# Five of eight shared-expert groups computed per tile inside the attention, with x1 kept on chip

### What does this kernel compute?

```python
x = x + attention(layernorm(x), ctx, mask) @ Wo.T + bo          # this is x1 in the kernel
xf = layernorm(x)
scores = sigmoid(xf @ gate_weight.T)                             # 32 experts
topk_idx = best 6 experts of the best 4 of 8 groups, by scores + bias
tw = 2.5 * scores[topk_idx] / sum(scores[topk_idx])
routed = sum over chosen e of tw[e] * (silu(xf @ gate_e.T) * (xf @ up_e.T)) @ down_e.T
sh = silu(xf @ shared_gate_w.T) * (xf @ shared_up_w.T)           # 256 wide
out = x + routed + sh @ shared_down_w.T
```

### What does the change do?

For tiles 0 to 19 (groups 0 to 4) the shared expert is done tile by tile in the attention's pipeline: gate and up into score bank 0, down into score bank 1, between VectorE's readings of the scores' first half and the next tile's scores. The hidden values are made as `0.5 * (tanh(g/2) + 1) * g * u` with ScalarE's Tanh in place of Silu, and written to the tile's place in `store`. Groups 5 to 7 stay behind the attention, with the hidden values in `store` too. x1 is no longer stored to HBM: it lies in a ring of slots, in the space of the last eight experts' down weights and of `vbd`; those weights are loaded when groups 5 and 6 are done. The count of chosen experts starts earlier, its PSUM tiles move to other banks, and half of the stores of zero tails move from GpSimd's queue to ScalarE's.

```diff
+SE = 5
+TS = SE * B
+NX = NT - B - TS
...
-    x1d = nc.dram_tensor("x1d", (B * S, D), fp32, kind="Internal").ap()
...
+        x1w = wdn[:, (E - NX) * D:]
...
+        gate_ps = sc_ps[:, 0, 0:SI]
+        up_ps = sc_ps[:, 0, SI:2 * SI]
+        dn_ps = sc_ps[:, 1, 0:D]
+        sy_ps = [bank[0], bank[2]]
...
-        TAILS = [0, 4, 16, E]
+        TAILS = [0, 4, 16, 20, 24, 28, E]
... SyncE
-            def st_x1(t, m, s):
-                need(sp, "x1", t)
-                sp.dma_start(x1d[s * P + m * S:s * P + m * S + P, :], x1[:, m % 2, :]).then_inc(x1_st[m % 2], 16)
...
-            need(sp, "yaddr", 0, 5)
...
-            for j in range(RX):
+            for j in range(4):
                 ld_tile(j)
+            need(sp, "yaddr", 0, 5)
+            for j in range(4, RX):
+                ld_tile(j)
+            for s in range(SE, SB - 1):
+                need(sp, "base", s - SE, 2)
+                ld_down(E - NX + 4 * (s - SE))
... ScalarE, at lag 5
+            def half_tanh(t, m, s):
+                if t < TS:
+                    need(a, "up_ps", t)
+                    a.activation(store[:, t * D:(t + 1) * D], gate_ps, ACT.Tanh, scale=0.5).then_inc(S_["th"], 1)
... TensorE
             def qk(t, m, s):
                 need(pe, "qT", t)
                 freed(pe, "score_sub", t, 1)
+                if 0 <= t - 5 < TS:
+                    need(pe, "hidt", t - 5, 2)
+                if 0 <= t - 6 < TS:
+                    need(pe, "sbase", t - 6)
...
+                need(pe, "score_sub0", t + 4)
+                for g in range(2):
+                    for h in range(2):
+                        for k in range(KT):
+                            last = mm((gate_ps, up_ps)[g][:, h * P:(h + 1) * P],
+                                      wsgu[:, k, g * SI + h * P:g * SI + (h + 1) * P],
+                                      store[:, t * D + k * P:t * D + (k + 1) * P], start=k == 0, stop=k == KT - 1)
+                last.then_inc(S_["up_ps"], 1)
+
+            def dn(t, m, s):
+                if t >= TS:
+                    return
+                need(pe, "hidt", t, 2)
+                need(pe, "score_sub0", t + 5)
+                for k in range(KT):
+                    last = mm(dn_ps, store[:, t * D + k * P:t * D + (k + 1) * P], wsdn[:, k, :], start=k == 0,
+                              stop=k == KT - 1)
+                last.then_inc(S_["dn_ps"], 1)
...
                 at_tile(tile, 3, tr_x2)
+                at_tile(tile, 4, up)
+                at_tile(tile, 5, dn)
+                at_tile(tile, 3, s_early)
+                at_tile(tile, 4, count_early)
                 at_tile(tile, 1, pv(0))
...
-            for s in range(SB + 1):
-                if 0 < s < SB:
-                    for h in range(2):
-                        s_up(s, h)
...
+            for s in range(SE + 1, SB + 1):
+                if s < SB:
+                    s_up(s, 0)
+                if s == SE + 2:
+                    lay_table()
+                if s < SB:
+                    s_up(s, 1)
+                s_down(s - 1)
... VectorE
             def residual(t, m, s):
                 need(v, "y_ps", t)
-                stored(v, x1_st, m, s)
-                tt(x1[:, m % 2, :], y_ps, store[:, bass.ds(t * D, D)], ALU.add).then_inc(S_["x1"], 1)
+                if 4 <= t < TS + 4:
+                    need(v, "sbase", t - 4)
+                tt(x1_at(t), y_ps, store[:, bass.ds(t * D, D)], ALU.add).then_inc(S_["x1"], 1)
...
+                    if i == 0:
+                        need(v, "th", t)
+                        v.scalar_tensor_tensor(mine, mine, 1.0, gate_ps, ALU.add, ALU.mult).then_inc(S_["hidt"], 1)
+                    else:
+                        v.wait_ge(S_["hidt"], 2 * t + 1)
+                        v.scalar_tensor_tensor(mine, mine, 0.5, up_ps, ALU.mult, ALU.mult).then_inc(S_["hidt"], 1)
...
+            def add_shared(t, m, s):
+                if t < TS:
+                    need(v, "dn_ps", t)
+                    tt(store[:, t * D:(t + 1) * D], dn_ps, x1_at(t), ALU.add).then_inc(S_["sbase"], 1)
...
                 at_tile(tile, 3, residual)
                 at_tile(tile, 3, x1_stats)
                 at_tile(tile, 5, chosen_scores)
+                at_tile(tile, 5, gated(0))
+                at_tile(tile, 6, add_shared)
+                at_tile(tile, 5, gated(1))
```

More of the change, by code:

```diff
@@ L197, in build, with x1_at, x1_pair @@
         assert at <= WORK
-        xn, xnT, qT, o, oT, x1, probs, pT, rowb, wq_sb, wo_sb, wg_sb, kbd, vbd, maskb, repb = att
+        xn, xnT, qT, o, oT, _, probs, pT, rowb, wq_sb, wo_sb, wg_sb, kbd, vbd, maskb, repb = att
+        vbf = vbd.rearrange("p b c j n -> p b (c j n)")
+        def x1_at(t):
+            if t >= NT - B:
+                return vbf[:, t - (NT - B), 0:D]
+            slot = t % 4 if t < TS else t - TS
+            return x1w[:, slot * D:(slot + 1) * D]
+        def x1_pair(t):
+            if t >= NT - B:
+                return vbf[:, t - (NT - B):t - (NT - B) + 2, 0:D]
+            return x1w[:, (t - TS) * D:(t - TS + 2) * D].rearrange("p (b d) -> p b d", b=2)
         maskb, repb = maskb[0:C, :].bitcast(bf16), repb[0:C, :].bitcast(bf16)
@@ L254, in build @@
                      "gap mean1_ready norm1_ready tmp_ready var1_ready rstd1_ready "
-                     "xn xT_ps xnT q_ps qT scores score_max0 score_max1 score_sub probs pT_ps0 pT_ps1 pT_ps2 pT0 pT1 pT2 pv o_rcp o "
+                     "xn xT_ps xnT q_ps qT scores score_max0 score_max1 score_sub0 score_sub probs pT_ps0 pT_ps1 pT_ps2 pT0 pT1 pT2 pv o_rcp o "
                      "oT_ps oT y_ps x1 stats2 mv2 var2 rstd2 xn2 x2T_ps xn2T logits gate_exp "
@@ L280, in freed, with stored @@
             eng.wait_ge(S_[name], (t - (ring - 1)) * per)
[L282 to L288, removed]
+        def stored(eng, m, s):
+            if s:
+                eng.wait_ge(scat[m], s * 16 * TOPK)
         def read_out(eng, name, t, ahead):
@@ L313, in store_tails @@
             for r in starts:
-                eng.dma_start(rows[bass.ds(r, P), :], padrow[:, :]).then_inc(tails_st[part], 16)
+                eng.dma_start(rows[bass.ds(r, P), :], padrow[:, :]).then_inc(tails_st[min(part, 2)], 16)
         LEAD, LAG = 1, 6
@@ L374, in ld_experts @@
                         sp.wait_ge(S_["bo_parts"], 9)
-                    e0 = 4 * t - 2 * E
-                    sp.dma_start(wdn[:, e0 * D:(e0 + 4) * D].rearrange("p (e n) -> p e n", e=4),
-                                 edn[e0:e0 + 4].rearrange("e p n -> p e n")).then_inc(S_["ld_edn"], 16)
-            def st_x1(t, m, s):
-                need(sp, "x1", t)
-                sp.dma_start(x1d[s * P + m * S:s * P + m * S + P, :], x1[:, m % 2, :]).then_inc(x1_st[m % 2], 16)
+                    ld_down(4 * t - 2 * E)
             def step(tile):
-                at_tile(tile, 0, st_x1)
                 at_tile(tile, 0, ld_experts)
             over_tiles(step)
[L388 to L397, removed]
             store_tails(sp, mybir.EngineType.SP, 0)
@@ L406, in _ @@
             store_tails(sp, mybir.EngineType.SP, 1)
-            for s in range(2, SB):
-                ld_x1s(s)
             sp.wait_ge(S_["table"], 2)
-            need(sp, "yaddr", 0, 5)
             for q in range(3):
-                sp.wait_ge(tails_st[q], 16 * (TAILS[q + 1] - TAILS[q] + (q == 0)))
+                sp.wait_ge(tails_st[q], 16 * ((5, 12, 16)[q]))
             for one in scat:
@@ L589, in step @@
                 at_tile(tile, 4, ev_x2T)
+                at_tile(tile, 5, half_tanh)
                 at_tile(tile, -1, norm1)
@@ L596, in _ @@
             over_tiles(step)
-            for s in range(SB):
+            for s in range(SE, SB):
                 for h in range(2):
[L600 to L603, removed]
+                    a.wait_ge(S_["sg_ps"], 2 * (s - SE) + h + 1)
+                    if s > SE:
+                        a.wait_ge(S_["shh"], 4 * (s - SE - 1) + 2 * h + 2)
+                    a.activation(shg[:, h, :], ps8[2 * h], ACT.Tanh, scale=0.5).then_inc(S_["shg"], 1)
+                    if s < SE + 2:
+                        store_tails(a, mybir.EngineType.Activation, 2 + 2 * (s - SE) + h)
+            for one in scat:
+                a.wait_ge(one, 16 * TOPK * NT // 4)
+            a.wait_ge(S_["ld_egu"], 16 * (E // 2))
             a.wait_ge(S_["table"], 2)
@@ L632, in ev_ye @@
                 if i == 0:
-                    need(a, "base", SB - 1, 2)
+                    need(a, "base", SB - 1 - SE, 2)
                 if i >= YP:
@@ L781, in rank, with up, s_up @@
                 mm(rk_ps, onesb[:, :], selcum[:, :], start=False, stop=True).then_inc(S_["rank"], 1)
-            def s_up(s, h):
+            def up(t, m, s):
+                if t >= TS:
+                    return
+                if t == 0:
+                    pe.wait_ge(S_["ld_s"], 32)
+                need(pe, "score_sub0", t + 4)
[7 more added lines that the diff above has]
+            def dn(t, m, s):
```

(85 more changed lines are left out.)

63 lines of the change are left out of this document (29 added, 34 removed).

### Where does the old version spend its time?

How to read it: one execution, slowest core, us unless ns; L and a number is a source line. 1 busy time by engine, 2 the same in 40 slices (tenths; PEclk the granted TensorE clock), 3 DMA queues, 4 the chain that set the end, 5 groups by cost and what they waited for, 6 DMA issues and landing times.

```text
span 884.4 us, 17944 instructions
## 1 busy us (share of the span) xinstructions
PE 766.3 (87%) x5472; PEld 652.0 (74%) x5472; DVE 508.8 (58%) x1556; ACT 391.3 (44%) x822; POOL 549.0 (62%) x827
## 2 busy tenths in 40 slices
PE   3699988999989898659997999999899999899880
PEld 2488777777877777325557999988788889798870
DVE  4757776666767667323443232665556657556564
ACT  0255445444545444011112666655555646446540
POOL 0204888888888878884000003788778778787775
PEclk9799989888889898669998999999999999999995
DMA  9113444444444322438221556778788788778763
GB/s 290 41 40 118 138 138 142 143 153 143 137 138 141 122 88 88 144 107 304 65 73 57 169 167 200 234 234 247 219 244 258 230 232 258 234 228 240 233 208 95
DMA packets 120224, 149.02 MB, mean 169 GB/s; under 512 B 17265, under 2 KB 106741, under 8 KB 120002
## 3 DMA queue, kind: packets, MB, share of 16 engines
q1 hardware_dynamic: 99416, 94.33, 34.1%
q0 software_dynamic: 19200, 52.45, 19.5%
q10 hardware_dynamic: 1514, 1.09, 0.5%
HBM read 80.56 MB, written 67.26 MB: 167 GB/s over the span
## 4 chain that ended last, share of the span: by engine, by line
PE 41%; POOL 29%; issue 14%; DVE 5%; another core or an unknown queue 4%; DMA 2%; ACT 2%; SPq 1%; ACTq 1%; DVEq 1%; POOLq 0%
POOL rows L483 19%; PE sc_ps L894 17%; PE bank L904 8%; POOL firsts L474 7%; PE sc_ps L789 6%; PE sc_ps L878 4%; PE bank L800 3%; POOL rstd L490 2%; DVE work L1315 1%; DMA wdn<-in_gate_b 1%; ACT work L628 1%; POOL work L515 1%; DMA work<-rows 1%; DVE firsts L926 1%
## 5 line engine op out<-in xcount | busy, mean ns | idle before, releaser
L894 PE MATMUL sc_ps<-work 128*128 128x128 f32 x1792 | 226.0, 280 | 8.4 <-DVE work L1334 3.6
L894 PEld LDWEIGHTS sc_ps<-work 128*128 128x128 f32 x1792 | 214.8, 196 | 11.7 <-issue 6.6
L515 POOL DMA_INDIRECT work<-yrows,dest x192 | 186.2, 970 | 37.6 <-issue 15.6
L483 POOL DMA_INDIRECT rows<-work,dest x192 | 187.8, 978 | 32.3 <-issue 31.9
L474 POOL MEMSET work<- 128x304 f32 x192 | 76.0, 396 | 169.6 <-DMA yrows<-work 138.0
L1289 DVE TENSOR_TENSOR work<-work,sc_ps 128x256 f32<-128x256 f32 x112 | 47.0, 419 | 152.6 <-issue 82.7
L904 PE MATMUL bank<-wdn,work 128*128 x448 | 118.1, 386 | 15.0 <-issue 9.5
L904 PEld LDWEIGHTS bank<-wdn,work 128*128 128x128 f32 x448 | 76.9, 192 | 24.5 <-issue 18.5
L615 ACT ACTIVATE work<-sc_ps 128x256 f32<-128x256 f32 x112 | 42.8, 382 | 102.7 <-PE sc_ps L894 59.6
L637 ACT ACTIVATE work<-bank 128x512 f32<-128x512 f32 x112 | 66.8, 597 | 43.0 <-PE bank L904 24.3
L1315 DVE SCALAR_TENSOR_TENSOR work<-work 128x256 f32<-128x256 f32 x160 | 76.9, 480 | 10.2 <-DMA work<-yrows,dest 6.8
(11 more groups left out here) (164 smaller groups left out, 1110.8 us busy)
## 6 DMA issues: line engine op xcount, KB each, us to landing
work<-rows SPq DMA_DIRECT2D x224, 128.0 KB
yrows<-work SPq DMA_DIRECT2D x224, 128.0 KB
wgu<-in_egu SPq DMA_DIRECT2D x16, 512.0 KB
store<-in_x SPq DMA_DIRECT2D x8, 512.0 KB, 10.2
x1d<-work SPq DMA_DIRECT2D x32, 128.0 KB
wdn<-in_edn SPq DMA_DIRECT2D x8, 512.0 KB
work<-x1d SPq DMA_DIRECT2D x8, 512.0 KB, 3.7
out<-work SPq DMA_DIRECT2D x32, 128.0 KB
```

Source lines behind the costliest of these rows:

```text
L483: pool.indirect_dma_start(rows[:, :], bass.IndirectOffsetOnAxis(ap=dest[:, t, k:k + 1], axis=0), rowb[:, m, :], None).then_inc(scat[m], 16)
L515: pool.indirect_dma_start(yg[:, g % RG, :], None, yrows[0:n * P, :], bass.IndirectOffsetOnAxis(ap=dest[:, t, k:k + 1], axis=0)).then_inc(l ...
L894: last = mm(ps8[2 + m % 2][:, (2 * w + g) * P:(2 * w + g + 1) * P], wst[w][m % 2][:, k * 2 * I + g * I:k * 2 * I + (g + 1) * I], xeT[:, m ...
```

### What were the times without the change?

| | |
|---|---|
| median of three runs | 882.97 us |
| the profiled execution's own time | 886.06 us |
| its span in the profile | 884.4 us |
| mean granted TensorE clock | 0.909 |
| TensorE (PE) busy | 766.3 us, 87% |
| VectorE (DVE) busy | 508.8 us, 58% |
| ScalarE (ACT) busy | 391.3 us, 44% |
| GpSimd (POOL) busy | 549.0 us, 62% |
| moved by DMA | 149.02 MB |

### What happened to the run time?

Change in run time: -3.4%.

The changed kernel takes 852.26 us (median of 10 runs, 848.22 to 859.02), the kernel before 883.04 us beside it (10 runs, 878.89 to 888.66). The ratio is 0.9656, with a 95% interval of 0.9619 to 0.9692, so 30.8 us are gone. The profiled execution took 855.46 us, its span is 853.7 us.

A forecast was written before the change was run, and what follows sets the result against it. It took GpSimd to bound attention tiles before, TensorE at about 11.0 us after, and TensorE alone to set the end behind the attention. 883 - 46 + 22 = 859 us, between 840 and 882.

The forecast's parts named there:

- five of eight groups: Behind the attention: five groups of gate-up and down matmuls, 10.3 us each, leave TensorE's run, 51.6 us off the path.
- new period of about 11.0 us: In the attention: TensorE replaces GpSimd as the bound, at about 11.0 us for a tile, 1.1 us above before.
- the period before: In the attention before the change: GpSimd sets a tile's period, about 9.9 us, ten tiles in 100 us.
- 22 us for twenty tiles: In the attention: the longer tile period gives back 22 us over the twenty tiles that take in matmuls.
- the clock down as an estimate: In the attention: TensorE needs 11.5 us for a tile at the present clock, an estimated 10.6 at 1.00.
- The allowance for new waiting behind the attention: Behind the attention: 5 us of new waiting while three remaining groups, 31 us, hide schedule, table and loads; 46 us go.
- The strongest way to the other side: In the attention: scores wait for gating, a tile takes 12.4 us, 893 us in all; slower by over 1% had 0.11.
- The forecast's two terms: Whole kernel: 46 us less behind the attention and 22 us more from twenty longer attention tiles.

The follow-up runs named there:

- second profile: The changed kernel itself, unaltered, profiled again on the chip of the last three experiments: 851.12 us, 0.9649 of the kernel before.
- nothing per tile: Changed kernel without the shared expert's per-tile matmuls, Tanh, gating, add and their waits for tiles 0 to 19: 818.18 us, 0.9435 of the kernel before.

### Why was the prediction right, and where its terms were off?

The forecast was faster, at 859 us with a range of 840 to 882; measured were 852.26 us. The main cause of the outcome is the one that it named: five of eight groups, 51.6 us of gate-up and down matmuls, left a stretch in which TensorE alone set the end, and that stretch, from the counts of the regions (the end of the attention) to the first expert matmul, fell from 92.0 to 50.9 us (48.1 in a second profile, on another chip). The attention took the same matmuls in, and its end came 17.0 us later (9.8 in the second profile), not 51.6.

The forecast had a new period of about 11.0 us for a tile of the attention, with TensorE as the bound. That holds. GpSimd makes one reciprocal deviation, `rstd`, for each tile; in the changed kernel these follow each other by 10.6 to 11.3 us where tiles carry the work, and TensorE is busy for 147.51 of 150 us at a granted clock of 1.00:

```profile
191.60 0.57 POOL rstd L495
...
202.44 0.57 POOL rstd L495
...
213.62 0.57 POOL rstd L495
...
224.75 0.57 POOL rstd L495
```

With the moved matmuls alone, without the other per-tile operations, TensorE was busy for all of 150 us and a tile took 10.58 us, on a chip that runs the kernel before in 869.8 us.

What the prediction got wrong there is the period before. It took it as 9.9 us, bounded by GpSimd alone, though GpSimd's 83.35 us busy and 10.1 of issue leave 6.5 of the 100 us open. The same rows of the kernel before stand 10.6 and 9.5 us apart:

```profile
198.87 0.57 POOL rstd L490
...
209.46 0.57 POOL rstd L490
...
218.99 0.58 POOL rstd L490
```

Only the short intervals are GpSimd's. In the longer ones, of 10.6 or 11.2 us, its small operation waits for VectorE's variance (seven such waits, 10.0 us, from 150 to 300 us), and that stands on VectorE behind an operation (`place`) that by the kernel's code needs TensorE's rank matmul and had waited 2.9 us when it started at 208.12. From the third to the twenty-second `rstd` (75.8 to 271.0 us) the mean is 10.27 us, and the changed kernel's is 11.03 us (81.0 to 290.6). Nineteen intervals cost 14.4 us, where the prediction had 22 us for twenty tiles. TensorE had slack in the shorter tiles, 9.6 us in 100 ahead of the rank matmul, and part of the added matmuls went there: that wait is gone.

The rest was paid by the clock. Before, the granted clock is a mean of 0.87 over stretches at 1.2 and at 2.4 GHz (0.50 and 1.00 in the rows below); with all matmuls per tile it is 1.00, 2.4 GHz throughout, and matmuls that did not change are faster: transposes 276 ns instead of 321, scores 315 instead of 385. The table by stretch of the kernel before shows the two levels in neighbouring tiles (us, busy us (x instructions) of PE, PEld, DVE, ACT and POOL, granted clock, DMA share, GB/s):

```profile
198.50:201.50 3.00, 3.00 (x23) 2.69 (x20) 2.03 (x6) 1.15 (x3) 2.62 (x6) 0.50 0.39 145
202.00:214.00 12.00, 11.77 (x105) 9.99 (x104) 8.36 (x33) 5.38 (x12) 9.73 (x16) 1.00 0.40 134
215.50:221.50 6.00, 4.73 (x34) 3.75 (x35) 3.12 (x14) 2.70 (x8) 5.39 (x9) 0.50 0.56 175
```

TensorE had waited 1.79 us ahead of the rank matmul at 196.64 and 1.96 us ahead of the one at 216.77. The clock and the slack belong together in this trace: from 120 to 270 us TensorE waits ahead of every second rank matmul, seven times, and the clock falls to 0.50 seven times, each time during such a wait or within 2 us behind it; the tile that follows is a long one. In the changed kernel neither the wait nor the fall occurs in these 150 us. That filling the waits is what keeps the clock up was not tested by itself. The prediction had put the clock down as an estimate, 10.6 us at full clock against 11.5 (from its own rows, 8.9 x 0.88 + 2.6, it would be 10.4), and took 11.0 between them; 11.03 was measured.

The nearest test is a kernel with only the four matmuls of the shared expert's gate per tile: the attention, from the first to the last `rstd`, took 311.1 us with these 18 us of matmuls, and 311.6 us in the kernel before, without them, at clock 0.92 and 0.87. The Trainium skill, "TensorE: Matmul & The Clock Gate", section "What's actually happening", says that the clock gate passes half or all of the clock's pulses "based on how busy the PE has been recently". The trace agrees in its ends, 135.64 busy of 150 us at a mean of 0.87 before and 147.51 at 1.00 after, but a stretch's busy share does not order the kernels: with nothing per tile TensorE was busy 141.99 us at 0.85.

The allowance for new waiting behind the attention, 5 us, was too small: 51.6 us of matmuls left and the stretch lost 41.1, so 10.5 us were new waiting. The stretch now belongs to the chain of the table, the addresses and two late loads of down weights. With the matmuls left there halved, TensorE was busy for 24.3 us of it, against 32.8 to 33.9 us with all of them on the same chip, and the stretch took 48.5 us, against 48.3 to 51.5. With the two loads issued earlier it took 42.1 us, against 48.1 beside it. (That kernel took 842.44 us against 851.12; the runs of the two overlap, and only the 6.0 us of the stretch are shown to come from the loads.)

The strongest way to the other side, a chain through the score banks in which the next tile's scores wait for VectorE's gating operations, did not come about, but it was nearer than its place in the forecast. TensorE waited 1.7 us in 150 for the gating operations. With the per-tile matmuls left out and the Tanh, gating and add kept, the attention still took 317.4 us, against 305.9 with neither and 317.0 with the matmuls alone, all on one chip. Two limits of almost equal length lie over one another, so their costs do not add: all of it together cost 317.0 us on that chip. The clock alone does not make the 317.4 us, since from 150 to 300 us it was 0.83 in that kernel and in the one with neither; TensorE's waits for the gating, 6.1 us in 150, are what the trace shows besides.

Of the 30.7 us between the two spans, 41.1 less and 17.0 more are told by this. The other 6.6 us less lie in the experts, whose code is unchanged but for one wait; in the second profile they are 2.6. The forecast's two terms, 46 less and 22 more, came out as 41 less and 17 more, so their sum of 24 us less held; but both were off by 5 us in opposite ways, and that they cancelled is luck. The 17.0 themselves are three things: 15.4 us from the first to the last `rstd`, a first `rstd` that came 4.3 us later, which the second profile does not show, and 2.7 us less from the last `rstd` to the counts. What is left between 859 and 852.26 us is as large as the difference in the experts, which the forecast did not have.

What the other parts of the change are worth by themselves (x1 no longer goes through HBM, 149.02 MB moved before and 140.66 after; the count that starts earlier; the other queue for stores of zero tails) was not tried. An estimate for the attention: the kernel with nothing per tile has all of these parts and took 305.9 us there, and the kernel before, 311.6 us by 869.8 / 883.04, would take 306.9 on that chip, so about 1 us.

### What carries over to other kernels?

Before work is moved into a stage that looks full, split its period tile by tile: intervals that alternate between two lengths can have two bounds, and an engine that waits in the shorter ones has room there for part of the work. When TensorE's mean granted clock is below 1.00 in such a stage, look at what TensorE did before each fall; added matmuls that fill those waits can pay for part of themselves, so price them from the busy time at full clock. And once the matmuls that hid a chain of small steps are gone, read that chain to its last load: here it, and not the matmuls left, set what the move was worth.

### What was not expected of the hardware?

TensorE's mean clock over 150 us of the same pipeline went from 0.83 (vector and scalar operations alone) and 0.85 (nothing per tile) over 0.92 (four matmuls for a tile) to 1.00 (ten matmuls): a pipeline in which TensorE looks 90% busy (135.64 of 150 us before the change) ran at a mixture of its two levels, 1.2 and 2.4 GHz, and only the added matmuls brought it to 2.4 GHz throughout. More busy time did not by itself mean a higher clock: 141.99 of 150 us went with 0.85 and 135.64 with 0.87.

One kernel takes different times on different chips: the kernel before took 869.8 us on one and 884.3 us on another, and the attention with all per-tile work 317.0 us on the first and 325.3 us on the second, both at a clock of 1.00 from 120 to 270 us. What differs between the chips no run shows.
